# First two blocks' logits inside the recurrent stage's last outputs, the last slot tile of each group left out, and three shared blocks in front with five behind

**Profiler page.** How to read it: one execution, slowest core, us unless ns; L and a number is a source line. 1 busy time by engine, 2 the same in 40 slices (tenths; PEclk the granted TensorE clock), 3 DMA queues, 4 the chain that set the end, 5 groups by cost and what they waited for, 6 DMA issues and landing times.

```text
span 1377.6 us, 42900 instructions
## 1 busy us (share of the span) xinstructions
PE 1289.6 (94%) x14083; PEld 1112.2 (81%) x14083; DVE 977.9 (71%) x3663; ACT 797.2 (58%) x2055; POOL 825.9 (60%) x881
## 2 busy tenths in 40 slices
PE   5899999999999999999999899998769999999981
PEld 4688888888888888888888677787758888888861
DVE  6567777777777777777778898896668433644775
ACT  3677777777777777777677667505524444444420
POOL 3177776677767677676776212454577774406776
PEclk9999999999999999999999999999789999999996
DMA  6333323233232322323231000004247787757855
GB/s 195 96 117 101 110 83 103 75 102 103 90 103 74 103 91 94 111 74 103 78 100 48 1 1 1 13 2 161 95 143 248 244 283 234 219 170 233 259 182 160
DMA packets 126715, 165.47 MB, mean 120 GB/s; under 512 B 13936, under 2 KB 101104, under 8 KB 126128
## 3 DMA queue, kind: packets, MB, share of 16 engines
q1 hardware_dynamic: 112544, 129.48, 29.5%
q0 software_dynamic: 12288, 33.57, 7.5%
q10 hardware_dynamic: 1808, 1.45, 0.4%
HBM read 89.86 MB, written 74.58 MB: 119 GB/s over the span
## 4 chain that ended last, share of the span: by engine, by line
PE 74%; POOL 9%; DVE 6%; issue 5%; ACT 2%; DMA 1%; POOLq 0%; DVEq 0%; ACTq 0%
PE at_pj L100 11%; PE at_pj L101 9%; PE at_pj L102 9%; PE at_sc L548 8%; POOL xd L1842 7%; PE at_sc L536 6%; PE ex_yp L1673 4%; PE ex_up L1657 4%; PE at_ob L574 4%; PE ex_gp L1657 4%; PE ex_tp L1645 2%; PE rec_px L1092 2%; PE rec_pz L1092 1%; DVE rec_conv L1310 1%; POOL ex_back L1854 1%
## 5 line engine op out<-in xcount | busy, mean ns | idle before, releaser
L648 ACT ACTIVATE at_prob<-at_prob,at_least 128x257 f32<-128x257 f32 x512 | 257.0, 503 | 140.2 <-DVE at_least L780 140.2
L703 POOL TENSOR_TENSOR at_prob<-at_prob,at_inv 128x514 f32<-128x514 f32 x256 | 264.9, 1045 | 81.4 <-DVE at_inv L788 72.1
L697 POOL TENSOR_TENSOR c_ctx_lo<-c_ctx_raw,c_ctx_hi 128x1028 fp32r<-128x1028 f32 x63 | 151.2, 2400 | 123.2 <-ACT c_ctx_hi L640 123.2
L780 DVE CUSTOM_DVE_ANT_0 at_prob<-at_sc,c_mask_add 128x257 f32<-128x257 f32 x512 | 198.7, 422 | 0.0
L100 PE MATMUL at_pj<-c_wh,c_ctx_hi 128*128 128x256 f32 x512 | 162.9, 318 | 0.0
L100 PE MATMUL at_pj<-c_ctx_hi,c_wh 128*128 128x258 f32 (+1 forms) x512 | 145.3, 284 | 3.5 <-PEq L127 3.5
L101 PE MATMUL at_pj<-c_ctx_hi,c_wl 128*128 128x258 f32 (+1 forms) x512 | 145.4, 284 | 0.0
L102 PE MATMUL at_pj<-c_ctx_lo,c_wh 128*128 128x258 f32 (+1 forms) x512 | 145.1, 283 | 0.0
L101 PE MATMUL at_pj<-c_wh,c_ctx_lo 128*128 128x256 f32 x512 | 144.1, 281 | 0.0
L102 PE MATMUL at_pj<-c_wl,c_ctx_hi 128*128 128x256 f32 x512 | 143.7, 281 | 0.0
L548 PE MATMUL at_sc<-g_ident,at_prob 128*128 128x128 f32 x1024 | 132.5, 275 | 0.4 <-DVE at_least L780 0.3
(11 more groups left out here) (334 smaller groups left out, 3351.2 us busy)
## 6 DMA issues: line engine op xcount, KB each, us to landing
c_ctx_raw<-in_ctxT SPq DMA_DIRECT2D x64, 514.0 KB, 3.8
k_gate<-xd SPq DMA_DIRECT2D x88, 256.0 KB, 3.6
yd<-k_conv SPq DMA_DIRECT2D x88, 256.0 KB, 2.9
xd<-k_gate SPq DMA_DIRECT2D x62, 256.0 KB, 3.0
xd<-k_gate SPq DMA_DIRECT2D x31, 384.0 KB, 2.8
ex_weights<-in_w_exp SPq DMA_DIRECT2D x4, 1536.0 KB, 11.2
g_x_tok<-in_x SPq DMA_DIRECT2D x8, 512.0 KB, 10.3
out<-g_x_tok SPq DMA_DIRECT2D x8, 512.0 KB, 3.6
```

The source lines that it names most:

```text
L648: nc.scalar.activation(prob[:, b, g, :], prob[:, b, g, :], ACT.Exp, bias=least[b][:, g:g + 1], scale=-1.0, accum_out=total[b][:, g:g + 1]) ...
L697: nc.gpsimd.tensor_tensor(ctx_lo[par][:, :, :], ctx_raw[par][:, :, :], ctx_hi[par][:, :, :].bitcast(F32), ALU.subtract).then_inc(S["ctx_lo ...
L703: nc.gpsimd.tensor_tensor(prob[:, b, 2 * h:2 * h + 2, :], prob[:, b, 2 * h:2 * h + 2, :], inv[b][:, 2 * h:2 * h + 2].unsqueeze(2).to_broad ...
L780: nc.vector.tensor_tensor_reduce(out=prob[:, b, g, :], in0=sc[g][:, 0:KEYS], in1=c["mask_add"][:, :], scale=-SCALE, scalar=-NEG, op0=ALU.a ...
```

**Timings so far.**

| what | value |
|---|---|
| median of three runs | 1380.53 us (1378.36 to 1380.69) |
| the profiled execution | 1379.37 us, span 1377.6 us |
| mean granted TensorE clock | 0.972 |
| busy: PE, DVE, ACT, POOL | 1289.6, 977.9, 797.2, 825.9 us |
| PE's last output product of the recurrent stage ends | about 948.2 us |
| POOL's 96 sends (line 1842) | 94.0 us busy, 29.3 us idle before them; the last starts at 1096.23 us |
| pair products (lines 1645 to 1673) | from 1025.5 to 1318 us |
| POOL's 96 gathers of groups two and three (line 1854) | from 1244.61 to 1370.5 us |

**Task.**

```python
# recurrent block: y = sigmoid(z) * x_s4, then the output product
x = x + (sigmoid(z) * x_s4) @ W_out + b_out
# experts, on hidden = layernorm(x), 4096 tokens
scores = sigmoid(hidden @ gate_w.T)                 # 16 experts
choice = scores + e_bias                            # two best of four groups, then four best experts
weight = scores[top4] / sum(scores[top4]) * 2.5
y = sum over the four chosen experts of weight * (silu(h @ Wg) * (h @ Wu)) @ Wd
shared = (silu(h @ Sg) * (h @ Su)) @ Sd             # every token
x = x + y + shared
```

**Patch.**

- On PE the transposes, logits and token products of blocks 0 and 1 stand among the four output tiles of block 7. DVE takes the low halves in `outputs` of blocks 6 and 7, after the second tile. Variance and inverse deviation of the first half come one block earlier and now span 16 tiles; ACT loads its tables by hand-placed calls and takes the first group's scores before the rest. The first two blocks' logits use other PSUM banks.
- On DVE the first group's routing begins first, with the variance and inverse of the second half between its steps.
- The last slot tile of each group is not transposed or multiplied. A group of n tiles holds 512 n rows, and 16 experts fill at most 4 n + 15 slot tiles with them, of 4 n + 16.
- Three blocks' shared products (NF) stand ahead of the pairs, five behind.

```diff
-NF = 4
+NF = 3
...
-        def outputs(g):
+        def outputs(g, tiles=range(TPB)):
             pe.wait_ge(S["gated"], (g + 1) * ECH)
-            for t in range(TPB):
+            for t in tiles:
...
-        for g in range(1, NB):
-            if g + 1 < NB:
-                direct(g + 1)
+        for g in range(1, NB - 1):
+            direct(g + 1)
             outputs(g)
-            if g == NB - 2:
-                ex["transposes"](pe, 0)
+        ex["transposes"](pe, 0)
+        ex["logits"](pe, 0)
+        ex["transposes"](pe, 1)
+        outputs(NB - 1, (0,))
+        ex["to_tokens"](pe, 0)
+        outputs(NB - 1, (1,))
+        ex["logits"](pe, 1)
+        outputs(NB - 1, (2,))
+        ex["to_tokens"](pe, 1)
+        outputs(NB - 1, (3,))
...
                 nc.vector.bn_aggr(c["mv"][:, ti, :], stats[t % 2][:, :]).then_inc(S["stat_step"], 1)
+                if g >= NB - 2 and t == 1:
+                    ex["low"](dve, g - (NB - 2))
...
-            if g == NB - 2:
+            if g == NB - 3:
                 ex["inverse"](dve, 0)
-            if g == NB - 1:
-                ex["low"](dve, 0)
             outputs(g)
...
-            if g == NB - 3:
+            if g == NB - 4:
                 ex["variance"](dve, 0)
...
-    TILES = (slice(0, NT - 2 * TPB), slice(NT - 2 * TPB, NT))
+    TILES = (slice(0, NT // 2), slice(NT // 2, NT))
+    lg_of = lambda b: up[:, :] if b < 2 else lg_exp
+    tok_of = lambda lo, hi: (gp if hi <= 2 * TPB * NE else flat)[:, lo:hi]
     group_of = [i for i, n in enumerate(SLOT_TILES) for _ in range(n // 2)]
+    ends_of_groups = [PAIR0[i] + n // 2 - 1 for i, n in enumerate(SLOT_TILES)]
+    tiles_of = lambda p: range(1 if p in ends_of_groups else 2)
...
+    def logits(pe, b):
+        pe.wait_ge(S["hi_ready"], (b + 1) * CH)
+        pe.wait_ge(S["lo_ready"], (b + 1) * CH)
+        wait(pe, S["logT_ready"], b)
+        if b == 0:
+            pe.wait_ge(S["gw_ready"], 2)
+        for ci in range(CH):
+            nc.tensor.matmul(lg_of(b), gw[:, ci, :], xT[b % 2][0][:, ci, :], start=ci == 0, stop=False)
+            last = nc.tensor.matmul(lg_of(b), gw[:, ci, :], xT[b % 2][1][:, ci, :], start=False, stop=ci == CH - 1)
+        last.then_inc(S["lg_ready"], 1)
+
+    def to_tokens(pe, b):
+        pe.wait_ge(S["logT_ready"], b + 1)
+        pe.wait_ge(S["cleared"], 2)
+        for t in range(TPB):
+            ti = b * TPB + t
+            last = nc.tensor.matmul(tok_of(ti * NE, (ti + 1) * NE), logT[:, t * P:(t + 1) * P], pick[:, :],
+                                    start=True, stop=True)
+        last.then_inc(S["tok_ready"], 1)
...
             if s == 0:
                 pe.wait_ge(S["sh_ready"], 2)
+                pe.wait_ge(S["score_ready"], 1)
...
         shared_gate(0)
-        pe.wait_ge(S["gw_ready"], 2)
-        pe.wait_ge(rec["x_ready"], NT)
-        logits(0)
-        pe_transposes(pe, 1)
         shared_up(0)
-        to_tokens(0)
-        logits(1)
-        to_tokens(1)
         pe_transposes(pe, 2)
         shared_gate(1)
+        pe.wait_ge(rec["x_ready"], NT)
         places(0)
-        logits(2)
+        logits(pe, 2)
         shared_up(1)
         pe_transposes(pe, 3)
...
         places(1)
-        logits(7)
-        to_tokens(7)
-        shared_gate(3)
-        shared_up(3)
+        logits(pe, 7)
+        to_tokens(pe, 7)
         shared_down(2)
-        shared_down(3)
...
             for ci in range(CH):
-                for t in range(2):
+                for t in tiles_of(p):
                     n0 = (ci * 2 + t) * P
...
         normalise(0)
         normalise(1)
+        nc.scalar.activation(c["warm"][:, :], c["rstd"][:, 0:1], ACT.Silu)
         act.wait_ge(rec["gated"], (NB - 1) * ECH)
         high(0)
         logits_out(0)
         high(1)
+        logits_out(1)
+        sigmoid(0)
+        act.wait_ge(rec["x_ready"], NT)
+        normalise(2)
+        shared_silu(0)
         deviation(1)
-        normalise(2)
-        logits_out(1)
-        shared_silu(0)
-        sigmoid(0)
+        nc.scalar.activation(c["warm"][:, :], c["rstd"][:, 0:1], ACT.Silu)
         high(2)
         normalise(3)
...
-        shared_silu(3)
-        shared_high(3)
...
 
+        group_sums(0)
         variance(dve, 1)
-        low(dve, 1)
+        group_places(0)
         inverse(dve, 1)
-        route(0)
+        best_four(0)
+        mark(0)
         low(dve, 2)
         shared_hidden(0)
...
-        shared_hidden(3)
         tile_experts(0, 0)
         tile_experts(0, 1)
         shared_add(2)
-        shared_low_hidden(3)
-        shared_add(3)
```

More of the change, by code:

```diff
@@ L1388, in moe @@
     xT = [[m.sb(f"xT{k}{i}", [P, CH, BLK], F32R) for k in ("h", "l")] for i in range(2)]
+    logT, score = m.sb("logT", [P, BLK]), m.sb("score", [P, NT, NE])
     weights = m.sb("weights", [P, NE * WE])
@@ L1392, in moe @@
     e_bias = m.sb("e_bias", [P, NE])
-    logT = m.sb("logT", [P, BLK])
-    score, choice = m.sb("score", [P, NT, NE]), m.sb("choice", [P, NT, NE])
+    choice = m.sb("choice", [P, NT, NE])
     gbeats = [m.sb(f"gbeats{i}", [P, GT, NG]) for i in range(3)]
@@ L1434, in moe @@
     flat = yp[1][:, :, :].rearrange("p t d -> p (t d)")
-    lg_tok, lg_exp = flat[:, 0:NT * NE], flat[:, BLK:2 * BLK]
+    lg_exp = flat[:, BLK:2 * BLK]
     counts = [x[:, 0:(n + 1) * NE] for x, n in zip((gp, yp[0][:, 0:2, :].rearrange("p t d -> p (t d)"),
@@ L1516, in pe_transposes @@
         last.then_inc(S["tp_ready"], 1)
-    def program_pe(pe):
[L1519 to L1535, removed]
+    def logits(pe, b):
[16 more added lines that the diff above has]
+        last.then_inc(S["tok_ready"], 1)
+    def program_pe(pe):
         def products(bank, kind, s):
@@ L1558, in shared_up @@
             wait(pe, S["s_h"], s)
+            if s == 0:
+                pe.wait_ge(S["logT_ready"], 2)
             products(up, 1, s).then_inc(S["su_ready"], 1)
@@ L1590, in program_pe @@
         shared_gate(0)
-        pe.wait_ge(S["gw_ready"], 2)
-        pe.wait_ge(rec["x_ready"], NT)
-        logits(0)
-        pe_transposes(pe, 1)
         shared_up(0)
-        to_tokens(0)
-        logits(1)
-        to_tokens(1)
         pe_transposes(pe, 2)
         shared_gate(1)
+        pe.wait_ge(rec["x_ready"], NT)
         places(0)
-        logits(2)
+        logits(pe, 2)
         shared_up(1)
         pe_transposes(pe, 3)
-        to_tokens(2)
+        to_tokens(pe, 2)
         shared_down(0)
         for b in (3, 4, 5):
-            logits(b)
+            logits(pe, b)
             pe_transposes(pe, b + 1)
-            to_tokens(b)
+            to_tokens(pe, b)
             if b == 4:
                 shared_down(1)
-        logits(6)
+        logits(pe, 6)
         pe_transposes(pe, 7)
-        to_tokens(6)
+        to_tokens(pe, 6)
         shared_gate(2)
@@ L1708, in normalise @@
         def normalise(b):
-            if b == NB - 2:
+            if b == NB // 2:
                 act.wait_ge(S["shift_ready"], 2)
@@ L1727, in logits_out @@
             wait(act, S["tok_ready"], b)
-            nc.scalar.activation(logT[:, :], lg_exp, ACT.Copy).then_inc(S["logT_ready"], 1)
+            nc.scalar.activation(logT[:, :], lg_of(b), ACT.Copy).then_inc(S["logT_ready"], 1)
         def shared_silu(s):
@@ L1747, in sigmoid @@
             nc.scalar.activation(score[:, tiles, :].rearrange("p t e -> p (t e)"),
-                                 lg_tok[:, tiles.start * NE:tiles.stop * NE], ACT.Sigmoid).then_inc(S["score_ready"], 1)
+                                 tok_of(tiles.start * NE, tiles.stop * NE), ACT.Sigmoid).then_inc(S["score_ready"], 1)
         act.wait_ge(rec["z_ready"], NB * ECH)
@@ L2171, in program_dve @@
             combine(ti)
-    return {"transposes": pe_transposes, "clear": clear, "variance": variance, "inverse": inverse, "low": low,
+    return {"transposes": pe_transposes, "logits": logits, "to_tokens": to_tokens, "clear": clear, "variance": variance, "inverse": inverse, "low": low,
             "shared_low": shared_low, "sp": program_sp, "pe": program_pe, "act": program_act, "pool": program_pool,
```

**Estimate beforehand.** The prediction took one chain to set the end: routing, POOL's 96 sends, then the pairs from pair 24 on. First send +6.0 us, less 3.1 for slot tiles, gave +2.9 us: 1383.5 us, range 1378 to 1388.

**Outcome.** About level: a run takes 0.33% more time than it did.

The changed kernel took 1385.43 us, the median of five runs (1383.08 to 1387.06), beside 1380.53 us. The ratio is 1.0033 with a 95% interval of 1.0022 to 1.0044, so 3.0 to 6.1 us slower. The profiled execution took 1384.84 us, span 1383.0 us.

The account below looks back on a forecast made before the run.

Parts of the forecast that it names:

- the main mechanism: From the recurrent outputs to the sends: outputs end later, POOL's constants become exposed, and the first send comes 6.0 us later.
- POOL's constants: Between the outputs' end and routing: made only at that end and no longer hidden, they delay routing by 4.0 us.
- The end of the outputs: End of the recurrent stage: near 958.7 us, or 959.7 with some slow-clock work after the waits, against 949.4 before.
- The two waits: On PE inside the last outputs: it waits twice for the low halves, some 2.3 us each.
- variance and inverse inside routing: Between routing's start and the first send: they add about 1.1 us to the 14.95 us that passed before.
- The first send: Start of POOL's sends after routing: at 979.8 us, 6.0 us later than before.
- The 3.1 us given back by leaving out the last slot tile of each group: In the pairs: half a pair less twice, 1.6 us from pair 23 and 1.5 us from pair 63.
- Pair 63's part: At pair 63, which releases the gathers: leaving out the last slot tile takes off 1.5 us.
- Pair 23's part: At pair 23, whose products follow the wait for pair 24's rows: leaving out the slot tile takes off 1.6 us.
- PE would wait longer: Ahead of pair 24: fewer shared blocks in front start the pairs earlier, but they only wait longer for the sends.
- The fifth shared block behind the pairs: Behind the pairs: it fits beside the gathers, with no time added in the sum.
- The sum: Whole kernel: 6.0 us later first send less 3.1 us from the slot tiles, +2.9 us.

**Why the prediction was right.**

The prediction was 1383.5 us, 3.0 over the kernel before, with a range of 1378 to 1388; measured were 1385.43 us, 4.9 over it by the medians and 3.0 to 6.1 by the ratio's interval. The direction and the main mechanism were right; one term of the sum was mis-sized, and that the sum came out is partly luck.

**The main cause of the loss: the last statistics of the recurrent stage end 10.6 us later, and with them the routing of the tokens.** The logits' move puts 4.4 us of work between the last output tiles on PE, in order (transposes of block 1 0.87, logits 1.0 and 0.9, token products 0.8 each, at full clock). PE also waits 2.12 and 2.42 us for ScalarE and DVE to make the low halves, and the lower clock behind the second wait adds 1.6 us (logits 1.85 us in place of 0.94, an output tile 2.46 in place of 1.73, from start to next start): 4.4 + 4.5 + 1.6 = 10.5 us. Before, routing waited for the scores and began 9.4 us after the last statistics; now it begins 4.1 us after them, behind POOL's constants, so 5.3 of the 10.6 us reach it. The logits' move alone made the kernel 6.6 us slower (4.6 to 8.6); the other two parts without it made it 3.2 us faster (1.0 to 5.4). With one output tile of PE between each handover, the same work done, the waits shrank to 0.39 us and none, the statistics ended 6.8 us earlier, and the kernel took 1379.06 us (ratio 0.9983, 0.9972 to 0.9993) in place of 1385.43 (1.0033, 1.0022 to 1.0044).

Point by point:

- *The end of the outputs*, put 10.3 us later (959.7 after 949.4), was 10.6 us later. The two waits, put at some 2.3 us each, were 2.12 and 2.42. (The two times that the prediction subtracts for it, 943.9 and 941.3, leave 2.6 and not 2.3.)
- *POOL's constants*, which start at the last statistics and had been hidden, held the first routing step back by 4.13 us, against 4.0. From that step to the first send it took 0.6 us more than before, where variance and inverse inside routing were put at 1.1. The first send came 5.9 us later, against 6.0. But the constants are not the only thing at that place. With them made earlier, the first send came 2.8 us earlier and the time stayed (ratio 1.0039): POOL then waited 5.10 us for the second group's slots.
- *The 3.1 us given back by leaving out the last slot tile of each group* is the step that was mis-sized. It is half a pair each time, put at 1.6 us from pair 23, the last of the first group, and 1.5 us from pair 63, the last of the second. Pair 63's part came as forecast: from pair 27's transposes to the first gather it took 130.4 us in all five traces without these tiles and 132.0 in the three with them. Pair 23's part did not come: the three pairs from pair 24's rows on took 10.40 us, where they took 9.80 before, so 0.6 us more. With the slot tiles left out and nothing else changed, PE came to these rows without a wait, and the three pairs took 8.98 us: this half pair gives back 0.8 us there, not 1.6. The rest of the loss, 1.4 us (10.40 less 8.98), went with the lower clock. PE waited 5.61 us for pair 24's rows, in place of 1.52, and the granted clock behind it was 0.62 in place of 1.00, so four transposes took 1.11 us in place of 0.66. The prediction saw that PE would wait longer, but not what the wait does to the clock. The shared block moved behind the pairs brings the longer wait: moved alone, it made it 6.71 us. The slot tiles alone brought the time down by 1.8 us (0.4 to 3.3).
- *The fifth shared block behind the pairs* was held to change nothing, and by itself it did not (ratio 1.0002, 0.9991 to 1.0014). But its trace shows two effects that the prediction had not seen: the gathers, without a wait of 1.89 us for a combination on DVE, take 123.6 us in place of 124.9, and the three pairs behind PE's longer wait for pair 24 take 2.4 us more at the lower clock.
- *The sum*, +2.9 us, is also what the two traces show from the first product with the recurrent state's output to the end (503.7 and 506.6 us), but by other terms: +5.9 at the first send, -0.2 up to pair 24's rows, +0.6 in the three pairs behind them, -1.5 up to the first gather, -1.9 in the gathers. That the sum fits is luck in part: the 1.6 us forecast for pair 23 did not come, and the gathers gave back 1.9 us that was not forecast. The measured 3.0 to 6.1 us begin just above it. Whether the traced pair was a favourable one, or some 1.5 us come from elsewhere, stays open.

**What to carry to other kernels.**

When work of a later stage is put into an engine's last pieces of an earlier one, leave a piece of the old work between each handover to another engine and back; without it the engine waits, and everything that hangs on the old stage's end moves with it. Before pulling one input of a step forward, list what else the step waits for and when that can start, the next group's share included. A saving in front of a wait is only a longer wait, and on TensorE it can cost more than nothing: here a block of work taken from in front of a wait made it 6.71 us in place of 1.52, and the work behind it took 2.4 us more.

**What the runs showed of the hardware.**

- A wait of TensorE can cost time behind it, through the clock. After the change the granted clock stood at 0.50 from 1108 us on, while PE still waited for pair 24's rows, and up to 1114 us, with work from 1111.11 on. Waits of 1.52 and 2.95 us at this place were followed by work at 1.00, and three pairs took 9.80 and 9.87 us; behind 6.71 us they took 12.19. With a half pair among them, they took 8.98 us without a wait, 10.07 and 10.40 behind waits of 5.52 and 5.61, 11.19 and 11.40 behind 6.74 and 6.73.
- The length of the wait alone did not decide it. Among the outputs, a wait of 2.12 us cost nothing behind it and one of 2.42 us, nine microseconds later, was followed by an output tile of 2.62 us in place of 1.97; the 2.95 us above left the clock at 1.00. Before the change, the work from 977.03 us on, behind a wait of 2.00 us, ran at 0.50.
- POOL issues an indirect DMA of 128 rows every 1.27 us (0.96 busy, 0.30 between) in the traces before and after, apart from single ones that are busy for up to 1.8 us; gathers take 0.94 in place of 0.96. In the six traces where the sends of the first two groups never waited for slots, the 96th started 122.4 to 124.5 us after the first.
- A table load on ScalarE took 1.28 us. The Trainium skill, "ScalarE: Activation LUTs", section "What ACT_TABLE_LOAD costs", gives 1283 ns for the load and about 1380 ns more for a drain at every switch to another set. The traces agree with the load and show no drain of that length: before the change a load at 955.30 us was followed by its activation at 956.59.
